# Earlier statistics and queries for batches 1 and 2, and another order of the DMA queue, in a fused attention and expert kernel on eight cores

## The diff under test

Batch 2's statistics go from beat 2 to -17, on DVE behind `maximum(0, 1)`. Its transposes go from beat 7 to 5, the product from 9 to 7, the high part from 10 to 8, the low part from 11 to 9. Batch 1's product and high part go from beat -7 to -12, its subtraction and low part from -4 to -10. `values_in(1)` goes one beat earlier, -7 and -6. At beats -13, -10 and -9 TensorE issues one matmul of zeros each, into bank 4. On SP batch 1's query writes come between the second and the third key stack; the negated maxima of a job come ahead of the query stack of the same `k`, the writes of the next batch behind it; `xr` is issued at `k = 1` behind the negated maxima and ahead of batch 2's query writes.

```diff
+AWAKE_AT = (-13, -10, -9)
-VALUES_AT = {(0, 0): -17, (0, 1): -16, (1, 0): -6, (1, 1): -5, (2, 0): 0, (2, 1): 1, (3, 0): 39, (3, 1): 40}
+VALUES_AT = {(0, 0): -17, (0, 1): -16, (1, 0): -7, (1, 1): -6, (2, 0): 0, (2, 1): 1, (3, 0): 39, (3, 1): 40}
-STATS_AT = {2: 2, 8: 3}
-DIRECT_LOW, LOW1, LOW1_OUT = 2, -4, -4
+STATS_AT = {-17: 2, 8: 3}
+DIRECT_LOW, LOW1, LOW1_OUT = 2, -10, -10
-TURN_AT, TURNED_AT = {-14: 1, 7: 2, 15: 3}, {-13: 1, 8: 2, 16: 3}
-QUERIES_AT, HIGH_AT, LOW_AT = {-7: 1, 9: 2, 17: 3}, {-7: 1, 10: 2, 18: 3}, {11: 2, 19: 3}
+TURN_AT, TURNED_AT = {-14: 1, 5: 2, 15: 3}, {-13: 1, 6: 2, 16: 3}
+QUERIES_AT, HIGH_AT, LOW_AT = {-12: 1, 7: 2, 17: 3}, {-12: 1, 8: 2, 18: 3}, {9: 2, 19: 3}
...
-AWAKE = {"loads": 6, "rows": 6, "first": 1, "rows1": 2, "raw": 1, "weighed": 1,
+AWAKE = {"loads": 6, "rows": 6, "first": 1, "waits": 1, "rows1": 2, "raw": 1, "weighed": 1,
...
-            for a in range(GH):
-                stack_keys(a)
-            load_queries(1)
+            stack_keys(0)
+            stack_keys(1)
+            write_queries(1, 0)
+            write_queries(1, 1)
+            stack_keys(2)
+            stack_keys(3)
+            stack_queries(1)
             for k in range(JOBS):
                 if k:
                     load_negated(k)
-                if 0 < k < B - 1:
-                    load_queries(k + 1)
                 if k == 1:
                     sp.dma_start(xr[:], xT).then_inc(s["ld_xr"], 16)
+                if 1 < k < B:
+                    stack_queries(k)
+                if 0 < k < B - 1:
+                    write_queries(k + 1, 0)
+                    write_queries(k + 1, 1)
...
                 if beat in QUERIES_AT:
                     pe.wait_ge(s["ld_wf"], 16)
                     queries(QUERIES_AT[beat])
+                if beat in AWAKE_AT:
+                    pe.wait_ge(s["qd_low2"], 1)
+                    stay_awake(SCORES[0], AWAKE["waits"])
```

More of the change, by code:

```diff
@@ L347, in stack_queries @@
                         .then_inc(s[f"q_st{2 * b + h}"], 16)
[L349 to L352, removed]
             def load_negated(k):
```

## What the kernel has to compute

```python
x = x + xattn0(layernorm(x), ctx)   # 16 heads of 8, softmax over 154 keys, biases on q, k, v, out
x = x + ffn0(layernorm(x))          # router of 8 experts, one per token, 256 places each in token order
x = x + xattn1(layernorm(x), ctx)   # 8 heads of 64
x = x + ffn1(layernorm(x))          # 16 experts, 4 per token out of 2 of 4 groups, and a shared one
```

## Where the time went without the edit

| | us |
|---|---|
| median of 3 runs | 159.16 (158.66 to 159.88) |
| profiled execution | 158.15 |
| its span, slowest core (core 1) | 156.4 |
| spans of cores 0 to 7 | 153.1, 156.4, 155.2, 152.9, 153.4, 155.4, 153.5, 152.3 |
| TensorE busy, core 1 | 139.6 (89%) |
| DVE, ScalarE, GpSimd busy | 107.5, 84.9, 34.9 |

### Its profile

The page is one execution under the profiler, slowest core; times in us unless marked ns, Lnnn a source line. Parts: engine busy times, 40 slices in busy tenths (PEclk is TensorE's granted clock), DMA queues, the critical chain, the costliest instruction groups (busy, mean ns, idle before and its releaser), DMA issues.

```text
span 156.4 us, 2669 instructions; the slowest of 8 cores (152.3 to 156.4 us)
## 1 busy us (share of the span) xinstructions
PE 139.6 (89%) x909; PEld 77.8 (50%) x909; DVE 107.5 (69%) x312; ACT 84.9 (54%) x186; POOL 34.9 (22%) x44
## 2 busy tenths in 40 slices
PE   6859968988898598989989999999999999999892
PEld 1523826633342143345444343223638689977791
DVE  5488696856985347498586797585666587354882
ACT  3438514575665256574475657877340569415920
POOL 5439980087910580000100000000000300001000
PEclk9999999999999879999999999999999999999999
DMA  4851215310258375005009004000000000000001
GB/s 88 221 189 21 81 29 117 113 48 0 69 144 234 131 221 161 33 0 162 0 2 302 17 3 123 0 6 0 0 0 0 4 0 0 0 4 2 0 0 34
DMA packets 7552, 10.01 MB, mean 64 GB/s; under 512 B 2060, under 2 KB 6148, under 8 KB 7412
## 3 DMA queue, kind: packets, MB, share of 16 engines
q1 hardware_dynamic: 6944, 9.33, 20.4%
q10 hardware_dynamic: 596, 0.53, 1.4%
HBM read 8.12 MB, written 1.67 MB: 63 GB/s over the span
## 4 chain that ended last, share of the span: by engine, by line
PE 64%; DVE 13%; DMA 9%; issue 4%; ACT 4%; POOL 3%; SPq 1%; DVEq 0%; POOLq 0%; ACTq 0%
PE banks L827 12%; PE banks L814 8%; PE banks L798 6%; DVE mx L1267 6%; DMA asked<-negm 4%; PE banks L730 4%; DMA xs<-x 3%; PE banks L1150 3%; PE banks L1085 3%; PE banks L1059 3%; PE banks L1179 2%; PE banks L750 2%; POOL xn L409 2%; PE banks L859 2%; PE banks L684 2%
## 5 line engine op out<-in xcount | busy, mean ns | idle before, releaser
L1267 DVE TENSOR_REDUCE mx<-banks 128x4 f32<-128x616 f32 x64 | 48.9, 795 | 21.1 <-PE banks L798 20.7
L545 ACT ACTIVATE pt<-banks 128x512 f32<-128x512 f32 x80 | 45.3, 594 | 24.1 <-PE banks L814 23.9
L814 PE MATMUL banks<-asked,keys 128*128 128x512 f16 x80 | 30.7, 388 | 3.8 <-DMA asked<-negm 2.5
L798 PE MATMUL banks<-keys,asked 128*128 128x308 f16 x128 | 27.6, 299 | 2.6 <-DVE mx L1267 2.5
L827 PE MATMUL banks<-pt,v 128*32 128x512 f32 x192 | 26.4, 623 | 0.3 <-DVE ao L1284 0.3
L814 PEld LDWEIGHTS banks<-asked,keys 128*128 128x128 f16 x80 | 8.1, 103 | 23.2 <-ACT pt L545 11.5
L798 PEld LDWEIGHTS banks<-keys,asked 128*128 128x128 f16 x128 | 11.8, 101 | 13.8 <-DVE mx L1267 5.4
L445 POOL TENSOR_TENSOR rstd<-ve,consts_f 128x2 f32<-128x2 f32 x3 | 2.2, 720 | 73.2 <-DVE ve L1215 56.9
L409 POOL TENSOR_SCALAR xn<-xs,mv,rstd 128x128 f32<-128x128 f32 x12 | 9.4, 794 | 0.3
L584 ACT ACTIVATE oT<-banks 128x512 f32<-128x512 f32 x8 | 4.8, 597 | 7.5 <-PE banks L827 7.5
L684 PE MATMUL banks<-zeros 128*128 128x512 bf16 x24 | 7.3, 441 | 1.2 <-DVE zeros L1230 1.2
(11 more groups left out here) (229 smaller groups left out, 223.1 us busy)
## 6 DMA issues: line engine op xcount, KB each, us to landing
w_late_s<-w_late SPq DMA_DIRECT2D x4, 596.0 KB, 4.3
q_parts<-qp SPq DMA_DIRECT2D x9, 128.0 KB, 2.3
asked<-q_parts SPq DMA_DIRECT2D x6, 192.0 KB, 3.0
xs<-x SPq DMA_DIRECT2D x4, 256.0 KB, 7.5
xr<-xT SPq DMA_DIRECT2D x1, 1024.0 KB, 7.2
consts_b<-const_b SPq DMA_DIRECT2D x1, 608.0 KB, 6.3
wkv<-w_kv SPq DMA_DIRECT2D x1, 451.5 KB
k_parts<-kp SPq DMA_DIRECT2D x3, 115.5 KB
```

The costliest lines, as they stand in the source:

```text
L545: a.activation(pt0[:, t % PT, :], ps[SCORES[t % 2]], ACT.Exp, scale=SCALE0).then_inc(s["a_exp"], 1)
L798: last = mm(ps[MAXIMA[t % 2] + r][:, 0:2 * NK], qst[:, b, g, i * P:(i + 1) * P], kst[:, key_at(b, g), r * 2 * NK:(r + 1) * 2 * NK], start= ...
L814: mm(ps[SCORES[t % 2]], kst[:, key_at(b, g), j * P:(j + 1) * P], qst[:, b, g, :], start=True, stop=True).then_inc(s["a_s"], 1)
L1267: v.reduce_max(mx[:, k % 2, :, m % 2, m // 2].rearrange("p (r a) -> p r a", r=2), banks[:, at:at + 2, 0:2 * NK].rearrange("p r (a k) -> p ...
```

## Timing with the edit

| | before | after |
|---|---|---|
| median of 4 runs | 158.91 (158.52 to 159.88) | 154.48 (154.38 to 154.89) |
| profiled execution | 158.15 | 154.38 |
| its slowest core's span | 156.4 | 152.6 |

A forecast was written before the change was run, and what follows sets the result against it. Bound: TensorE's stall before `score(20)`, from job 2's maxima late on SP's queue. Stall, DVE lead and clock cut the slowest span by 4.5 to 151.9, the profiled time to 153.65; half the median's 1.0 excess gave 154.2, range 152.6 to 156.8.

The forecast's parts named there:

- The bound and part 4: SP's queue delays job 2's maxima; reordered, `score(20)` waits for no DMA and starts at 49.56, gaining 3.06 on core 1.
- Rival (b): On SP's queue `xr` drags job 1's negated maxima or batch 2's writes: 155.5 to 157, chance 0.08.
- (d): Rival at `score(20)`: the change does nothing, batch 2's stack becomes what is late: 158 to 159, chance 0.06.
- Part 1: Batch 2's statistics at beat -17 cost DVE 1.4 us; the row of seven maxima starts 0.2 late.
- Part 2: Batch 1's queries at beats -12 and -10 with three dummies: `maxima_turn(0)` 0.86 late, beat 0 unmoved, +-0.1.
- The two cancel: Prologue: the 0.86 lost before `maxima_turn(0)` returns behind it, as the query product no longer stands there.
- only that of -10 is on the path: Of the dummies at beats -13, -10 and -9, only one, 0.22 us, delays TensorE.
- (c): Rival in the prologue: the first negated maxima land late, beat 0 comes 3.1 us late: 158 to 161, chance 0.06.
- Part 3: Batch 2's steps earlier in the loop: DVE becomes the bound, `maxima_turn(2)` at 42.55 instead of 43.14, a 0.6 lead.
- Clock: Core 1 ran 53 to 60 us at 0.76 of full clock; without the stall 1.6 us comes back.
- Rival (a): One core per execution still loses clock, in the prologue or beats 10 to 13: 155.4 to 156.8, chance 0.20.
- The sum: Span of core 1: 156.4 - 3.06 - 1.6 = 151.7; slowest core 151.9, 4.5 less; time 154.2.

The follow-up runs named there:

- experiment 2: The changed kernel with SP's old order in the loop over jobs: 156.23 us, ratio 0.9874.
- experiment 8: The changed kernel with GpSimd instead of DVE adding EPS to batch 2's variance: 154.45 us, ratio 0.9727.
- experiment 4: The changed kernel with batch 1's queries at their old beats and the old order of key stacks and writes: 154.91 us, ratio 0.9811.
- experiment 1: The kernel before with only SP's loop order changed: 154.11 us, ratio 0.9768.
- experiment 10: The kernel before with SP's new loop order and batch 3's statistics at beat 3 instead of 8: 155.71 us, ratio 0.9811.
- the pieces: The changed kernel with GpSimd's clear of `v0` in eight memsets instead of one, run twice: 156.63 and 156.73 us, ratios 0.9853 and 0.9851.

## Review

### Why the prediction was right, and where it was not

**The bound and part 4: right, and shown from both sides.** The wait for job 2's maxima came from the order on SP's queue. That order alone gives 0.9768, and taking it out of the changed kernel brings the wait back with a flight of 6.32 us for 8 KB. `xr` was issued at 33.97 on core 4 with the maxima ahead of it, and no score waited for a DMA. Both halves of what the prediction said of the queue, the late issue and the flight, are borne out (experiment 2). Rival (b) fell, and (d) with it: the stack behind the maxima was in time.

The Trainium skill, "DMA: Bandwidth & Descriptors", section "Queues, rings and completion order", has each engine take a queue's descriptors in ring order. The traces agree: behind `xr` 8 KB took 6.79 and 6.32 us, ahead of it nothing waited. Whether the 8 KB stood behind the 1 MB in each ring or only shared the DMA engines with it no run tells apart; the new order avoids both.

**Part 1: the step that failed.** It said that the statistics cost 1.4 us and that the row of maxima starts 0.2 late. They cost 1.4 + 1.9 on DVE. The price was taken from a place where GpSimd stood still; at -17 GpSimd clears `v0`, and the last of the nine operations can't run beside it. Without that operation (experiment 8) the third maximum starts at once and `score(0)` is 0.5 to 0.8 earlier. The prediction read GpSimd's row for when GpSimd comes free, not for what it does to DVE.

The Trainium skill, "SBUF — State Buffer", section "Who interferes with whom", states the rule that bore on this: a `tensor_scalar` of DVE can take the port pair that it shares with GpSimd, held exclusively for a whole instruction, so that the second to come is fully blocked, while `tensor_reduce` doesn't contend on trn2. The traces agree on both: 2.08 us against 0.17 for the addition, and 0.8 us for each reduction beside the same clear. Here eight short memsets in a row held DVE for all of them, with no gap between them in the records.

**Part 2: half right.** "The two cancel" holds for the query product: with it back behind the first turn (experiment 4) `score(0)` comes at the same time. But "only that of -10 is on the path" was wrong. The prediction had the dummy of beat -13 in a wait for DVE; it stands behind that wait, and with the hold of part 1 nothing is left to hide it. Two are on the path, and the three cost 0.43 instead of 0.22. Beat 0 was forecast to stay where it is, +-0.1; it came 0.9 to 1.2 late. On core 4 it is 0.92: 0.52 go with the hold (experiment 8; the dummy of -13 costs nothing then, as the product waits for ScalarE's copy). The other 0.40 are there without the hold too: in experiment 8 the product starts 5.50 us behind the first maximum, where it was forecast (20.1 - 14.62 = 5.48), but takes 1.10 us from a standstill where 0.86 was counted, and from the subtraction to the first turn it is 1.76 where 1.6 was counted. The first negated maxima came in time, the three writes too, and (c) fell.

**Part 3: right in kind and size.** From `score(0)` to `maxima_turn(2)` it is 15.30 us instead of 15.68, a lead of 0.4 where 0.6 was forecast; DVE is the bound in beats 8 to 13, TensorE waits 0.71 us at 40.32, and moving 1.4 us of DVE's work out of it gives 0.9. In sum the turn of job 2 comes 0.5 to 0.8 later than before, where it was forecast 0.6 earlier. The gain is not in this part at all: experiment 1, which lacks parts 1 to 3, gets to the logits before the changed kernel does.

**Clock: right.** No fall in 64 core executions, against 73 in 168 of before, and the 1.6 counted for core 1 was 1.64 there and 1.67 on core 5. Rival (a) did not come. That the wait at `score(20)` had to do with the falls is borne out by experiment 1, 2 falls in 32 against 21 in 56 on one chip, and less clearly by experiment 10; that a wait is enough for one is not, as core 2 of before waited longest, 2.75 us, and kept its clock. What prevents the falls is not settled: SP's order alone leaves 2 of 32, the changed kernel without its dummies 1 of 32, and neither differs from the other or from 0 of 64 by enough to say that the dummies do it. Rival (a) was well founded for kernels near this one, as the 12 falls in 64 of the pieces show.

**The sum.** Counted from the first maximum, core 1 was to gain 3.06 + 1.6 = 4.66 and gained 47.85 - 44.44 = 3.41: 1.25 less, which is beat 0's 1.1 and the 0.2 of part 3. The slowest span was to be 151.9 and was 152.6. The time came out at 154.48 for a forecast of 154.2 since most of the half microsecond set aside for the spread of the runs was not needed: the median lies 0.1 above the profiled execution, as there are no falls left to spread it. So two errors, of 0.7 and of 0.4 us, went against each other, and the forecast is better than its steps.

### What to carry to other kernels

Read what a small transfer has ahead of it on its queue, both instructions that wait and bytes: one change of order was worth all of 4 us here, and moving work on three engines besides was worth nothing more until the next bound was relieved. When an operation is moved, take its price from a row where the neighbour engine does what it will do at the new place; for a `tensor_scalar` of DVE that neighbour is GpSimd. And measure from an event inside the kernel, not from its start, when that event comes up to 3 us earlier or later from core to core.

### What the runs showed of the hardware

- A DVE addition on 128 x 4 values took 0.17 us alone and 2.08 beside a GpSimd memset of 2.02; eight memsets one behind the other held it for 2.51. Reductions out of the banks took 0.8 each beside the same memset.
- 8 KB on SP's queue took 4.89 to 7.02 us to land when issued 0.6 us behind 1 MB (kernel before, all cores), and 5.53 to 6.32 when issued 1.2 us behind it (experiment 2, the six cores that waited).
- A fall of the clock from 2.4 to 1.2 GHz cost 1.67 us in the prologue and 1.64 behind the wait at `score(20)`, one for one to the end, and it can lie ahead of the first instruction in which two programs differ: the kernel with the pieces fell on 12 of 64 cores, the changed one on 0 of 64. That is open.
- The part of the time outside the slowest span was 1.74 to 1.88 us in kernels with DVE's addition, and 2.00 to 2.12 in the three where GpSimd makes it. What adds the 0.3 was not tried.
